# Projecting V in pieces between the second scores, and casting W3 one tile at a time, in an attention and mixture-of-experts kernel on eight cores

## What was changed

V is no longer projected as a whole ahead of the second scores. Eight pieces are done before them, and the other 24 (five for each of the first four blocks, four for the fifth) between the second scores of those blocks. V pieces and second scores take turns in the ring of three PSUM banks, and ScalarE copies each piece out in the same order as it writes the exponentials. Since wv is now alive while `pt` is in use, all of wv lies in the place of wqk: it is loaded after the last projection of half 0, and the wqk of half 1 only after the last V piece, one quarter after each of four blocks. The W3 casts behind the scatters in half 0 wait each for the one before. The casts are 6, 6 and 14 instead of 4, 6, 4 and 12 in the stages up to the end of half 0. The zero stores of the experts' slots go two instead of four behind each load of x, the other 19 behind the last.

```diff
 ROUTE = 2
+V_AHEAD = 8
+V_STEP = (5, 5, 5, 5, 4)
 LAG = 2
 ONES2 = float(np.array([0x3F803F80], np.uint32).view(np.float32)[0])
 AHEAD = (5, 3)
 ORDER = (1, 3, 6, 9, 12, 15, 14, 13, 11, 10, 8, 7, 5, 4, 2, 0)
-NC_LN = 4
+NC_LN = 6
 NC_MID = 6
-NC_V = 4
 NC_QK = 2
-NC_HALF = ((0, 1, 1, 1, 1, 1, 1, 1, 1, 1, 1, 1, 1, 0, 0, 0),
+NC_HALF = ((0, 0, 1, 1, 1, 1, 1, 1, 1, 1, 1, 1, 1, 1, 1, 1),
            (0, 0, 0, 0, 0, 2, 2, 1, 1, 1, 1, 1, 1, 0, 0, 0))
...
+V_BEFORE = [groups_until(i, 0) + j * NH * n_ch(i) // n for i, n in enumerate(V_STEP) for j in range(n)]
+
+
+def item(g):
+    return g + V_AHEAD + sum(v <= g for v in V_BEFORE)
...
-        wv = [at(f"wv{k}", [128, 1024], BF16, A_PT + k * 2048 if k < 5 else A_W + (k - 5) * 2048)
+        wv = [at(f"wv{k}", [128, 1024], BF16, A_W + k * 2048)
               for k in range(KC)]
...
             for b in range(NXT, NB):
                 load_x(b)
-                for _ in range(4):
-                    if n_z < NBLK:
-                        e.dma_start(xg[n_z * 128:(n_z + 1) * 128, :], zt[:]).then_inc(d_zero, 16)
-                        n_z += 1
+                for _ in range(2):
+                    e.dma_start(xg[n_z * 128:(n_z + 1) * 128, :], zt[:]).then_inc(d_zero, 16)
+                    n_z += 1
+            for j in range(n_z, NBLK):
+                e.dma_start(xg[j * 128:(j + 1) * 128, :], zt[:]).then_inc(d_zero, 16)
...
+            def wait_cast(m):
+                h, c = m // HCH, m % HCH
+                gh = sum(c >= c1 for _, c1 in HG)
+                e.wait_ge(d_cv[h * 4 + gh], 16 * (c - HG[gh][0] + 1))
...
             for n in range(NC_LN):
-                e.wait_ge(v_xn, 8 + 2 * n)
+                e.wait_ge(v_xn, 6 + 2 * n)
                 cast_w3(m)
                 m += 1
-            e.wait_ge(v_xb, NB)
-            e.wait_ge(p_gt, NB)
-            e.wait_ge(d_zero, 16 * NBLK)
-            for k in range(5):
-                e.dma_start(wv[k][:], wv_l[:, k * 1024:(k + 1) * 1024]).then_inc(d_wv, 16)
             e.wait_ge(p_qk, NB)
-            for k in range(5, KC):
+            for k in range(KC):
                 e.dma_start(wv[k][:], wv_l[:, k * 1024:(k + 1) * 1024]).then_inc(d_wv, 16)
             e.wait_ge(v_rt, 2)
             e.wait_ge(a_xnr, NB)
+            e.wait_ge(d_zero, 16 * NBLK)
             e.memset(va_bh[:, :, :, 64], 1.0).then_inc(g_ones, 1)
...
             for half in range(2):
-                if half == 0:
-                    e.wait_ge(p_v, NB)
-                    for i in range(4):
-                        e.dma_start(wqk[:, i * 2048:(i + 1) * 2048],
-                                    wqk_l[1, :, i * 2048:(i + 1) * 2048]).then_inc(d_wqk, 16)
-                    for _ in range(NC_V):
-                        cast_w3(m)
-                        m += 1
-                else:
+                if half == 1:
                     e.wait_ge(p_s2, GR_HALF)
                     for _ in range(NC_MID):
                         cast_w3(m)
                         m += 1
                     e.wait_ge(p_qk, 2 * NB)
-                    e.wait_ge(p_v, NB)
+                    e.wait_ge(p_v, 2 * NB)
                     for _ in range(NC_QK):
                         cast_w3(m)
...
                     for _ in range(NC_HALF[half][p]):
+                        if half == 0:
+                            wait_cast(m - 1)
                         cast_w3(m)
                         m += 1
+                    if half == 0 and 6 <= p < 10:
+                        e.wait_ge(p_v, 2 * NB)
+                        e.wait_ge(d_wqk, 16 * (p - 2))
+                        e.dma_start(wqk[:, (p - 6) * 2048:(p - 5) * 2048],
+                                    wqk_l[1, :, (p - 6) * 2048:(p - 5) * 2048]).then_inc(d_wqk, 16)
...
+            n_i = 0
+
             def project_v(u):
+                nonlocal n_i
                 b, n = u // 2, u % 2
-                if n == 0 and b >= 2:
-                    e.wait_ge(a_v, b - 1)
-                o = 1536 + (b % 2) * 1024 + n * 512
+                if n_i >= 3:
+                    e.wait_ge(a_ex, n_i - 2)
+                o = (3 + n_i % 3) * 512
                 for k in range(KC):
                     r = e.matmul(pp[:, o:o + 512], xn[:, k * T + b * 128:k * T + (b + 1) * 128],
                                  wv[k][:, n * 512:(n + 1) * 512], start=k == 0, stop=k == KC - 1)
-                if n == 1:
-                    r.then_inc(p_v, 1)
-
+                r.then_inc(p_v, 1)
+                n_i += 1
...
-                e.wait_ge(a_ex, g + 1)
+                e.wait_ge(a_ex, item(g) + 1)
...
             def turned(half, p, h, c):
-                nonlocal n2
+                nonlocal n2, n_i
                 q = ORDER[p]
-                o = (3 + n2 % 3) * 512
-                if n2 >= 3:
-                    e.wait_ge(a_ex, n2 - 2)
+                o = (3 + n_i % 3) * 512
+                if n_i >= 3:
+                    e.wait_ge(a_ex, n_i - 2)
...
                 n2 += 1
+                n_i += 1
...
-                    e.wait_ge(a_ex, GR_HALF)
+                    e.wait_ge(a_ex, GR_HALF + 2 * NB)
...
                     if i == 0 and half == 0:
-                        while n_v < 2 * NB:
+                        while n_v < V_AHEAD:
                             project_v(n_v)
                             n_v += 1
-                        e.wait_ge(a_v, NB)
                         e.wait_ge(g_ones, 5)
                         e.wait_ge(v_rt, 2)
...
+                                while half == 0 and n_v < 2 * NB and V_BEFORE[n_v - V_AHEAD] == n2:
+                                    project_v(n_v)
+                                    n_v += 1
                                 turned(half, i, h, c)
-                            if (half == 0 and ROUTE <= p and i < 0
-                                    and 6 + (n1 - n_route) * 26 // 72 > n_v and n_v < 2 * NB):
+                            if half == 0 and c == 0 and i == -1 and h % 4 == 3 and n_v < V_AHEAD:
                                 project_v(n_v)
                                 n_v += 1
...
+            def values(u):
+                b, n = u // 2, u % 2
+                k = u if u < V_AHEAD else V_BEFORE[u - V_AHEAD] + u
+                e.wait_ge(p_v, u + 1)
+                o = (3 + k % 3) * 512
+                e.copy(va_bh[:, b, n * 8:(n + 1) * 8, 0:64],
+                       pp[:, o:o + 512].rearrange("p (h c) -> p h c", h=8)).then_inc(a_ex, 1)
+
...
                     for b in range(NB):
                         head_evicts(half, b)
                 if half == 0:
-                    for b in range(NB):
-                        if b == 2:
+                    for u in range(V_AHEAD):
+                        if u == 4:
                             e.wait_ge(v_dm, 1)
                             e.activation(gts[:, 32:48], gts[:, 48:64], AF.Exp).then_inc(a_e2, 1)
-                        if b == 11:
-                            e.wait_ge(v_rt, 2)
-                        e.wait_ge(p_v, b + 1)
-                        o = 1536 + (b % 2) * 1024
-                        e.copy(va_bh[:, b, :, 0:64],
-                               pp[:, o:o + 1024].rearrange("p (h c) -> p h c", h=16)).then_inc(a_v, 1)
+                        values(u)
+                    e.wait_ge(v_rt, 2)
+                n_v = V_AHEAD
                 for p in range(NB):
                     for h in range(NH):
                         for c in range(n_ch(p)):
+                            while half == 0 and n_v < 2 * NB and V_BEFORE[n_v - V_AHEAD] == n2:
+                                values(n_v)
+                                n_v += 1
                             w = min(512, (ORDER[p] + 1) * 128 - c * 512)
                             e.wait_ge(p_s2, n2 + 1)
                             if n2 >= NPT:
                                 e.wait_ge(p_pv, n2 - NPT + 1)
-                            o = (3 + n2 % 3) * 512
+                            o = (3 + (item(n2) if half == 0 else n2 + 2 * NB) % 3) * 512
                             e.activation(pt[n2 % NPT][:, 0:w], pp[:, o:o + w], AF.Exp).then_inc(a_ex, 1)
```

More of the change, by code:

```diff
@@ L225, in build_nc @@
         v_rps, v_rp, v_mx, v_nm, v_ao = sem("v_rps"), sem("v_rp"), sem("v_mx"), sem("v_nm"), sem("v_ao")
-        a_qt, a_v, a_ex, a_aot = sem("a_qt"), sem("a_v"), sem("a_ex"), sem("a_aot")
+        a_qt, a_ex, a_aot = sem("a_qt"), sem("a_ex"), sem("a_aot")
         p_xg, a_xg = sem("p_xg"), sem("a_xg")
@@ L667, in _ @@
                             n_v += 1
-                        n_route = n1
                     if i >= 0:
@@ L715, in turn_rows @@
                 r.then_inc(p_xg, 1)
-            e.wait_ge(a_ex, 2 * GR_HALF)
+            e.wait_ge(a_ex, 2 * GR_HALF + 2 * NB)
             for b in range(NB):
```

## The program it belongs to

```python
xn = layernorm(x)                       # x: (8, 2048, 1024) f32
q, k, v = xn @ Wq.T, xn @ Wk.T, xn @ Wv.T          # 16 heads of 64
q, k = rotary(q), rotary(k)
s = where(causal, -inf, q @ k.T * 64 ** -0.5)
att = (softmax(s) @ v) @ Wo.T
gate = softmax(where(top_2_of(xn @ Wg.T), xn @ Wg.T, -inf))   # 8 experts
ffn = sum_e gate_e * (silu(xn @ W1_e.T) * (xn @ W2_e.T)) @ W3_e.T   # hidden 2730
out = x + att + ffn
```

## Where the time went without the edit

| what | before |
|---|---|
| time, median of 3 runs | 2238.29 us (2236.52 to 2239.81) |
| the profiled execution: its own time, span of its slowest core | 2239.52 us, 2237.4 us |
| spans of the eight cores | 2218.3 to 2237.4 us |
| busy share of the span: TensorE, VectorE, ScalarE, GpSimd | 86%, 47%, 33%, 11% |
| mean granted clock of TensorE by core | 0.945 to 0.952 |
| a W3 cast (1024 KB written), 44 of them, median from issue to landing | 12.9 us |

### Its profile

How to read it: one execution, slowest core, us unless ns; L and a number is a source line. 1 busy time by engine, 2 the same in 40 slices (tenths; PEclk the granted TensorE clock), 3 DMA queues, 4 the chain that set the end, 5 groups by cost and what they waited for, 6 DMA issues and landing times.

```text
span 2237.4 us, 43667 instructions; the slowest of 8 cores (2218.3 to 2237.4 us)
## 1 busy us (share of the span) xinstructions
PE 1929.8 (86%) x17111; PEld 1362.9 (61%) x17111; DVE 1040.9 (47%) x2000; ACT 739.2 (33%) x1449; POOL 242.9 (11%) x353
## 2 busy tenths in 40 slices
PE   3898886589779998996999999999999999699860
PEld 2454345475247865896899998999998444233320
DVE  4777795337899832221222222222222456355644
ACT  1452245585238976332333333333333000000000
POOL 3002220000010000100101010111100000011106
PEclk8899998799899999998999999999999999799995
DMA  8933579858226578788787787878684578999998
GB/s 213 205 64 73 132 133 114 105 78 115 57 48 116 106 192 285 146 169 212 137 162 147 155 152 156 156 148 166 142 169 163 172 258 273 335 318 298 302 333 273
DMA packets 131160, 390.38 MB, mean 174 GB/s; under 512 B 13828, under 2 KB 48388, under 8 KB 123924
## 3 DMA queue, kind: packets, MB, share of 16 engines
q0 software_dynamic: 39024, 172.15, 43.4%
q1 hardware_dynamic: 67524, 142.56, 19.7%
q10 hardware_dynamic: 24416, 72.88, 9.6%
HBM read 449.63 MB, written 130.94 MB: 259 GB/s over the span
## 4 chain that ended last, share of the span: by engine, by line
PE 67%; DMA 17%; DVE 10%; issue 2%; ACT 2%; POOL 1%; SPq 1%; POOLq 0%; DVEq 0%; ACTq 0%
PE pp L763 32%; PE pp L793 12%; DVE cmx L1111 7%; DMA hq<-hid_d 5%; PE pp L537 4%; PE pp L624 4%; DMA mr_d<-mrow 3%; PE pp L585 3%; DMA hid_d<-hst 3%; PE pp L611 3%; PE pp L703 2%; DMA xt<-x 2%; PE pp L571 2%; PE pp L745 2%; DMA w<-w_b 1%
## 5 line engine op out<-in xcount | busy, mean ns | idle before, releaser
L763 PE MATMUL pp<-w,xgT 128*128 x6864 | 800.9, 273 | 1.0 <-DVE rs L1175 1.0
L763 PEld LDWEIGHTS pp<-w,xgT 128*128 128x128 bf16 x6864 | 654.9, 98 | 71.3 <-issue 1.5
L1185 DVE TENSOR_TENSOR hid<-sil,pp 128x256 bf16<-128x256 f32 (+1 forms) x440 | 182.4, 415 | 639.9 <-ACT sil L902 639.9
L793 PE MATMUL pp<-w,hq 128*128 x1716 | 389.4, 390 | 55.1 <-DMA hq<-hid_d 38.1
L1111 DVE TENSOR_REDUCE cmx<-pp 128x1 f32<-128x512 f32 (+3 forms) x640 | 350.5, 600 | 86.7 <-PE pp L585 45.4
L868 ACT ACTIVATE pt<-pp 128x512 bf16<-128x512 f32 (+3 forms) x640 | 302.0, 538 | 177.0 <-PE pp L624 92.7
L902 ACT ACTIVATE sil<-pp 128x256 f32<-128x256 f32 (+1 forms) x440 | 166.5, 379 | 529.1 <-PE pp L763 528.5
L793 PEld LDWEIGHTS pp<-w,hq 128*128 128x128 bf16 x1716 | 169.7, 100 | 274.5 <-issue 86.1
L585 PE MATMUL pp<-ka,qa 128*128 128x512 bf16 (+3 forms) x640 | 222.6, 363 | 72.9 <-DVE mrow L1126 31.8
L624 PE MATMUL pp<-qa,ka 128*128 128x128 bf16 x2176 | 221.8, 223 | 6.1 <-issue 6.0
L1211 DVE TENSOR_TENSOR yac<-yac,pp 128x512 f32<-128x512 f32 x234 | 157.8, 685 | 122.7 <-PE pp L793 121.7
(11 more groups left out here) (117 smaller groups left out, 1203.4 us busy)
## 6 DMA issues: line engine op xcount, KB each, us to landing
w<-w_l POOLq DMA_DIRECT2D x176, 512.0 KB, 17.0
w_b<-w_l POOLq DMA_DIRECT2D x44, 1024.0 KB, 12.9
w<-w_b ACTq DMA_DIRECT2D x34, 1024.0 KB, 13.8
hid_d<-hst SPq DMA_DIRECT2D x110, 256.0 KB, 9.8
hq<-hid_d SPq DMA_DIRECT2D x36, 768.0 KB
hq<-hid_d SPq DMA_DIRECT2D x36, 640.0 KB
y_d<-yac ACTq DMA_DIRECT2D x18, 1024.0 KB, 22.1
w<-w_b SPq DMA_DIRECT2D x10, 1024.0 KB, 32.0
```

The costliest lines, as they stand in the source:

```text
L763: r = e.matmul(pp[:, po:po + 256], xgT[:, k * SLOTS + i * 128:k * SLOTS + (i + 1) * 128], w12[c % 2][k][:, bass.ds(v, 256)], start=k == 0, ...
L793: r = e.matmul(pp[:, bank * 512:(bank + 1) * 512], hq[n_quad % 3][:, ho:ho + 128], w3[s % 2][c][:, bass.ds(v, 512)], start=c == 0, stop=c ...
L1185: e.tensor_tensor(hid[n % 4][:].rearrange("p (j s) -> p j s", j=2)[:, 0:w, :], sil[n % 2][:].rearrange("p (j s) -> p j s", j=2)[:, 0:w, :] ...
```

## Forecast, written ahead of the run

In the first attention half, TensorE, then VectorE, then full DMA engines with two long stores set the pace. Predicted 53 + 230 = 283 us instead of 322, 39 less, 4 taken back: 2238.3 - 35 gives 2203 us, range 2187 to 2224.

## Measured

Change in run time: -1.5%.

The kernel after takes 2201.71 us (median of 4 runs, 2199.31 to 2209.14), the kernel before 2237.40 us over the same sessions (4 runs, 2232.04 to 2239.81): the ratio is 0.9849, with a 95% interval of 0.9819 to 0.9880, so the change saves 36 us. Some executions of the kernels of this document were slower on one die or both, at a lower clock (2280 to 2490 us); the times and ratios that are given leave them out. The profiled execution took 2199.31 us, and its cores had spans of 2181.2 to 2197.4 us.

The account below looks back on a forecast made before the run.

Parts of the forecast that it names:

- The main cause: 340 to 420 us: DMA engines full, two mrow stores of 33.14 and 41.76 us hold VectorE and TensorE; both go.
- That one cast in flight keeps a store below a block's time: First attention half: one cast in flight, about 13 us, should keep a store below a block's time, removing two long stores.
- The first stretch of half 0 (first to second scores), held by VectorE once V has left it: 190 to 256 us: without 24 V pieces, VectorE holds it at about 48 us instead of 66; 53 with wv loading.
- The 5 us in the sum for the later load of wv: First stretch: some 5 us added because all eight wv pieces load behind the last first-half projection.
- The rest of half 0, bound by TensorE: After the first stretch: 217 us of TensorE work scaled by clock, 230 us with 5 to 6% of small gaps.
- Half 0 as a whole: First attention half, 190 to 512 us: 53 + 230 = 283 us instead of 322, 39 us less.
- That the 13 us are a gain: First half: moving 41.5 us of V pieces shortens the first stretch from 66 to 53 us; the rest takes 230.
- The sum: First half 53 + 230 = 283 us instead of 322, 39 less; 4 taken back; 2238.3 - 35 gives 2203 us.
- The other side that I had named: First half: serial casts delay wqk, store waits stay, V pieces add 25 us for 13 saved; 2250 us, slower 0.06.
- Nothing for the first 190 us: Before the first half's attention: 0 us counted, where two casts come in and 19 zero stores move back.
- Half 1 left out of the sum: The sum covers the first attention half, 190 to 512 us, and has no term for half 1.
- 4 us back for stores that still meet a cast: 4 us taken back from the 39 us gain for stores still meeting a cast with a wqk piece.

## Afterwards

### Why the forecast of 2203 us held, and which of its steps did not

The measured time is 2201.71 us, and the reason given first for it is the true one, but the total holds partly by luck: two terms that it left out nearly cancel. It also gave the V pieces a credit that they have not earned. The main cause of the gain is that GpSimd no longer issues eight casts and four wqk pieces at once: spreading them, alone, made half 0 48 us shorter.

**The main cause, right.** The kernel before sent four wqk pieces and eight W3 casts out within 6 us, at 315 us, when the scatters ended. The DMA engines then were full (shares of 1.00 and 1.01 over 80 us), two 4 KB stores of row maxima took 33.1 and 41.8 us, the single mrow buffer passed the wait to VectorE and TensorE, and TensorE was busy 40.1 us of 80 at clocks of 0.83 and 0.74. After the change the same 80 us have TensorE busy 75.9 us at 1.00, and no store of half 0 above 9.2 us. That it is the casts and not V is shown twice: with the casts and the wqk pieces in series as the only edit, half 0 fell from 330.9 to 282.9 us, and with the kernel after brought back to V as a whole it was 282.7. With V in pieces and eight casts at once again it was 325.6 us, with a store of 28 to 38 us on every core, though no wqk piece was with them.

**That one cast in flight keeps a store below a block's time: right**, and more than was needed. Without the wait of each cast for the one before, but with the casts in the same places (three at once behind the scatters, then one per block), attention ended at 771.2 us against 770.1, and the longest store of half 0 took 13.1 us. The trace of the kernel after says the same: from 344 to 445 us each cast on the slowest core was released by the block's load of the maxima, not by the end of the cast before it. The size of the burst counts, not the strict order.

**The first stretch of half 0 (first to second scores), held by VectorE once V has left it: right in size.** I took 13 us off it, it lost 15.5 (80.3 to 64.8). On the slowest core VectorE is busy 56.9 us of 65.3 there and TensorE 53.8. The 5 us in the sum for the later load of wv were not measured alone; TensorE waited 1.8 us for wv there. The rest of half 0, bound by TensorE, was put at 230 us and took 228.8; it had been 250.6, where the sum had counted 256, so 26 us were forecast off it and 21.8 came. Half 0 as a whole was to be 39 us shorter and was 37.3.

**That the 13 us are a gain: wrong.** The sum moved the V pieces from a stretch bound by TensorE to one that it also took to be bound by TensorE, and never asked what that second one would be without them: 41.5 us of TensorE's work were to shorten the one by 13 and would lengthen the other by about their own length. The other side that I had named had this term, 25 us paid for 13 saved, but tied it to stores that would still wait. Measured, the second stretch is 202.4 us with V whole and 228.8 with V in pieces: 26 us paid for 15.5 saved, half 0 293.6 us instead of 282.7. TensorE is the engine that ends last over the half, so work moved within the half only pays where it fills a gap of TensorE; here it opened one in the first stretch (busy 53.8 of 65.3 us, clock 0.83 on the slowest core) and filled a smaller one. Summed over the half and averaged over the cores, TensorE is busy 265 us with the pieces and 257 without, for the same matmuls, and idle 28 us instead of 26: most of the 11 us are longer busy time. The lower clock of the first stretch (0.83, against 0.98 with V whole) fits that; no run takes the clock alone. The gaps that the pieces were to fill were those of the burst: with eight casts at once left in, V in pieces made half 0 5 us shorter (330.9 to 325.6), not longer. The kernel with V whole again and all else kept had a ratio of 0.9810 (0.9792 to 0.9827), against 0.9849 (0.9819 to 0.9880) for the change as made. The intervals overlap, so that is no proof of a faster kernel, but V in pieces gives nothing here, and at the end of attention it is 5.7 us behind. On one chip, V whole had a half 0 of 282.7 us and V in pieces (with two casts of half 1 later, nothing else changed) one of 293.4. Half 1 gives some of it back: with V in pieces half 0 lasts longer, its casts come to their end earlier against the start of half 1, and the first store there took 8.6 to 11.7 us instead of 10.9 to 16.9.

**Nothing for the first 190 us: wrong by 8 us.** The first scores began at 168.0 instead of 176.1 us. With four zero stores behind each load of x put back, they began at 183.3. But the two terms do not simply add. With four casts in this stage instead of six, the mark is at 176.1 us with the old zero stores and at 168.1 with the new ones; with six it is at 183.3 and 168.0. So fewer zero stores ahead of the loads of x give 8 us with four casts and 15 with six, and the two more casts cost 7 us only among the old zero stores. (These kernels differ also in when wv is loaded; loading five of its pieces early again left the mark at 169.4 us.) I had called the two casts and the zero stores even, without a reason; the chain of waits before the change already had the SyncE queue's issues of zero stores (3.0 to 6.2 us in its longer pieces) ahead of loads of x.

**Half 1 left out of the sum: wrong by 10.6 us the other way.** I took 4 us back for stores that still meet a cast, and looked for them in half 0. They came in half 1, which went from 226.9 to 237.5 us. The casts behind the scatters now go on until the end of half 0, six more follow at once and two after the projections, as before; the first store of half 1 takes 8.6 to 11.7 us (before the change 1.2 to 6.8), and TensorE waits 4.0 us for it. With the serial casts as the only edit (two more of them, and a half 0 that is shorter by 11 us) this wait was 28.4 us and the store 30 to 40: the burst came back at the half's end, and half 1 took 257.3 us, 30 more than before, of the 48 gained. This is the other side that I had named (serial casts run past the end of the half); it was real, only smaller in the change as made. The other 6.6 us are longer waits for the loads of the maxima (2.2 us against 0.4), time in which TensorE waited for nothing that the profile shows (10.2 against 7.6) and TensorE's own busy time (202.8 against 200.1, at a mean clock of 0.93 against 0.96). With the two casts that follow the projections moved to later blocks, the first store landed in 1.2 to 1.4 us and the 4 us were gone, but the waits for the loads rose to 5.8 us and the half did not get shorter (239.4 us). Why half 1 is about 10 us longer even then stays open.

**The sum.** -8.1 us at the start, -37.3 in half 0, +10.6 in half 1 make -34.8 at the end of attention, and the kernel gained 36. Forecast were 0, -39 and +4. The total is right with -8 and +7 that were not in it, and that these two cancel is luck. The -37 of half 0 are -48 by the casts and +11 by V in pieces.

The Trainium skill's page "DMA: Bandwidth & Descriptors" (section "Queues, rings and completion order") says that each DMA engine takes turns between its queues, one packet at a time. If a store needed a single turn, it would by that rule wait for about one packet of the casts, 3 to 4 us by the estimate in the last section, however many casts are queued. Here it took 6.9 us at most on the slowest core with the casts one at a time and 33.1 and 41.8 us behind eight casts and four wqk pieces. Either the length of the other queue mattered, or a store takes many turns and finds a cast's packet at each of them (some 8 to 14 by the same estimate). The number of casts queued is not all: behind eight casts issued at once the first store took 9 to 16 us, and the next, begun some 20 us later, 28 to 38. No run here tells the two apart, and the measured lengths decide.

### What to carry to other kernels

Before giving an engine's work a new place, price the stretch it goes to without that work: if the same engine is the last to end over both stretches, nothing is won, and a gap opened where it came from can cost its clock too. A small transfer on the critical path is held up by the bulk transfers that are issued together ahead of it; look for a step after which a queue catches up with all that it owed, and spread that, and then look at the next such step, because casts that are put off come back there. Take such a change apart by marks of its stages, averaged over the cores: here parts of -8, -48, +11 and +11 us lay under one -36.

### What the runs showed of the hardware that was not expected

A 4 KB store, 1.2 us when little else ran, took 9.2 us at most in half 0 of the kernel after, where 1 MB casts go one at a time (6.9 on the slowest core), and 13.1 at most with three casts issued together, though stores and casts are on different queues. Behind eight casts issued together the first store took 9 to 16 us and the next 28 to 38. In the kernel before, behind four wqk pieces and then eight casts, the first store took 5 to 8 us and the next two 29 to 34 and 40 to 43. Within one such store the cast queue held nearly all of the engines' time in few, large packets; this is the kernel before from 338.0 to 371.5 us, transfers of the queues (kind: packets, MB, share of the 16 engines):

```profile
DMA packets 213, 3.74 MB, mean 112 GB/s; under 512 B 89, under 2 KB 97, under 8 KB 97
...
q0 software_dynamic: 175, 3.67, 98.4%
...
q1 hardware_dynamic: 34, 0.01, 0.2%
```

The 175 packets in 98.4% of 16 engines times 33.5 us are 3.0 us per packet as a mean. At least 51 of them hold under 512 B (89 in all, and the other queues have 38), so a large one held an engine for some 4 us. Both are estimates from these rows, and a small packet that waits for a large one to end waits up to about that long.

Issuing zero stores was not free either. In the kernel after with four zero stores (256 KB each) put back behind each load of x, the chain of waits of the slowest core has the SyncE queue spend 6.7 to 7.8 us on them ahead of a load (5.41 and 2.42 us once), while the DMA engines were at 0.92 of their time (60 to 110 us).
